# A routed expert stage: gelu in place in PSUM, a token-major second product, and gated rows added to the output by indirect DMA

### Which function is being tuned?

```python
def _token_moe(h, gate_W, gate_b, exp_W1, exp_b1, exp_W2, exp_b2):
    flat = h.reshape(-1, D)                       # 2048 x 256
    logits = flat @ gate_W + gate_b               # 8 experts
    top_v, top_i = jax.lax.top_k(logits, 2)
    w = jax.nn.softmax(top_v, axis=-1)
    w_full = zeros.at[arange(N)[:, None], top_i].add(w)
    for e in range(8):
        mid = gelu(flat @ exp_W1[e] + exp_b1[e])  # 256 -> 1024, exact gelu
        y_e = mid @ exp_W2[e] + exp_b2[e]         # 1024 -> 256
        out = out + w_full[:, e:e + 1] * y_e
x = x + _token_moe(layernorm(x), ...)
```

### What was edited?

Gelu writes its result back into the PSUM bank that the first product filled, and `dh` and `dl` are made from PSUM; the four banks are held until `dl` is done. The layer norm's scaled rows (`xf`) also stay in PSUM. The second product takes `dh` and `dl` as the stationary operand, so that its result has tokens on the partitions and isn't turned back. Each row in DRAM carries 4 more numbers (its token's number and gates), each expert has a region of 2048 rows of its own, and all of them are filled once in the latents phase. `X` is stored to the output ahead of the units; each unit's gated rows are added to it by two indirect DMAs with an add. The combine phase and the second buffer go away (their lines aren't shown in the diff). GpSimd splits weights in halves, ahead of its loop over the units' scatters. The routing's running sums take fewer steps.

```diff
+
+                fill = kv["fill"]
+                act.dma_start(fill["tile"][:, :, :], io["fill"]).then_inc(dump_in, 16)
                 act.wait_ge(x_in[C - 1], 16)
-                act.wait_ge(zero_set, 1)
-                for dram in kv["zeros"][:2]:
-                    act.dma_start(dram.rearrange("(p j) d -> p j d", p=P),
-                                  kv["zeros"][2][:, :].unsqueeze(1).to_broadcast([P, SLOTS // P, D])).then_inc(kv["zeros"][3], 16)
+                act.wait_ge(dump_in, 16)
+                rows = fill["rows"][0:E * REGION, :].rearrange("(n j p) d -> j p n d", j=2, p=P)
+                for j in range(2):
+                    act.dma_start(rows[j], fill["tile"][:, j, :].unsqueeze(1).to_broadcast([P, E * REGION // UT, ROWW])).then_inc(fill["done"], 16)
...
-                dve.tensor_scalar(tokens[:, n, :], h1[p][:, :], mv[2][:, p, 0:1], rs[2][:, p:p + 1],
+                dve.tensor_scalar(tokens[:, n, 0:D], h1[p][:, :], mv[2][:, p, 0:1], rs[2][:, p:p + 1],
...
-            for e in range(E):
-                link(dve.tensor_tensor(cumf[:, e + 2:e + 3], cumf[:, e + 1:e + 2], units[:, e:e + 1], ALU.add))
-            link(dve.tensor_copy(cum[:, :], cumf[:, :]))
-            link(dve.tensor_tensor(slot[:, :, :], run[:, 0:GRP, :], ps[:, 0:P].rearrange("p (g e) -> p g e", e=E), ALU.add))
-            link(dve.scalar_tensor_tensor(slot[:, :, :], cumf[:, 1:E + 1].unsqueeze(1).to_broadcast([P, GRP, E]), float(UT),
-                                          slot[:, :, :], ALU.mult, ALU.add))
+            link(dve.tensor_tensor(slot[:, :, :], run[0][:, 0:GRP, :], ps[:, 0:P].rearrange("p (g e) -> p g e", e=E), ALU.add))
+            link(dve.tensor_tensor(slot[:, :, :], slot[:, :, :], regions[:, :].unsqueeze(1).to_broadcast([P, GRP, E]), ALU.add))
...
+            sy.dma_start(out[0:REGION, :].rearrange("(g p) d -> p g d", p=P), X[:, :, :]).then_inc(s["kept"], 16)
+
+            def load(unit):
+                sy.dma_start(xs[:, :, :], rows[bass.ds(unit * UT, UT), :].rearrange("(j p) d -> p j d", p=P)).then_inc(s["x_in"], 16)
+
+            def expert(e, p, first, end):
+                shift = entry(sy, e + E + 2, E * REGION // UT - 1)
+                with sy.Fori(first, end) as u:
+                    sy.wait_ge(s["turned"], u + 1)
+                    sy.wait_ge(s["ahead"], u + 1)
+                    load(u + shift)
...
+            def scatter():
+                for j in range(2):
+                    pool.indirect_dma_start(out, bass.IndirectOffsetOnAxis(lot[:, j:j + 1], 0), yr[:, j, :], None,
+                                            compute_op=ALU.add).then_inc(s["added"], 16)
...
+            pool.wait_ge(keep["filled"], 48)
             for k in range(2):
                 for g in range(GRP):
                     pool.indirect_dma_start(rows, bass.IndirectOffsetOnAxis(pos[:, k, g:g + 1], 0),
                                             tokens[:, g, :], None).then_inc(s["copied"], 16)
             pool.wait_ge(s["nought"], 1)
+            pool.wait_ge(s["primed"], 2)
+            pool.wait_ge(s["kept"], 16)
+            scatter()
+            pool.tensor_tensor(gap[:, :], nought[:, :], nought[:, :], ALU.add).then_inc(s["gap"], 1)
+            for n in ("w1l", "w2l"):
+                pool.wait_ge(s[n], 1)
...
+            def split(i, e):
+                p, part = e % 2, raws[i][e % 2].shape[1] // 2
+                pool.wait_ge(w_in[i][p], 16 * (e // 2 + 1))
+                for c in range(2):
+                    r = slice(c * part, (c + 1) * part)
+                    shape = [P, part, raws[i][p].shape[2]]
+                    pool.tensor_tensor(highs[i][p][:, r, :], raws[i][p][:, r, :],
+                                       nought[:, :].unsqueeze(2).to_broadcast(shape), ALU.add).then_inc(s[("w1h", "w2h")[i]], 1)
+                for c in range(2):
+                    r = slice(c * part, (c + 1) * part)
+                    pool.wait_ge(s[("w1h", "w2h")[i]], 2 * e + c)
+                    pool.tensor_tensor(lows[i][p][:, r, :], raws[i][p][:, r, :], highs[i][p][:, r, :].bitcast(F32),
+                                       ALU.subtract).then_inc(s[("w1l", "w2l")[i]], 1)
+
             for e in range(E):
-                p = e % 2
+                first, end = entry(pool, e + 1), entry(pool, e + 2)
                 for i in range(2):
-                    if e:
-                        pool.wait_ge(w_in[i][p], 16 * (e // 2 + 1))
-                        if i == 0 and e >= 2:
-                            pool.wait_ge(s["down"], entry(pool, e) + 1)
-
-                        pool.tensor_tensor(highs[i][p][:, :, :], raws[i][p][:, :, :],
-                                           nought[:, :].unsqueeze(2).to_broadcast(list(raws[i][p].shape)),
-                                           ALU.add).then_inc(s[("w1h", "w2h")[i]], 1)
-                        low_part(pool, i, e, p)
+                    if e < E - 1:
+                        if i == 0 and e >= 1:
+                            pool.wait_ge(s["down"], first + 1)
+                        split(i, e + 1)
                     if e < E - 2:
-                        pool.wait_ge(s[("w1l", "w2l")[i]], e + 1)
-                        load(pool, i, e + 2, p)
+                        pool.wait_ge(s[("w1l", "w2l")[i]], 2 * e + 1)
+                        load_weights(pool, i, e + 2, e % 2)
+                with pool.Fori(first, end) as u:
+                    pool.wait_ge(s["lot"], u + 1)
+                    pool.wait_ge(s["yr"], 2 * u + 2)
+                    pool.wait_ge(s["added"], 32 * u + 32)
+                    pool.wait_ge(s["gap"], u + 1)
+                    pool.tensor_tensor(gap[:, :], nought[:, :], nought[:, :], ALU.add).then_inc(s["gap"], 1)
+                    scatter()
...
+            def turn_out(u):
+                act.wait_ge(s["turned"], u + 2)
+                for k in range(2):
+                    x = psX[:, UT * k:UT * k + UT]
+                    act.activation(x, x, ACT.Identity, bias=ln2[:, 1, k:k + 1], scale=ln2[:, 0, k:k + 1]).then_inc(s["xf"], 1)
+                act.wait_ge(s["xf"], 2 * (u + 1))
+                act.activation(xh[:, :, :], psX[:, :].rearrange("p (k t) -> p k t", k=2), ACT.Copy).then_inc(s["xh"], 1)
...
                         act.wait_ge(s["up"], 8 * u + f + 1)
-                        if f < 2:
-                            act.wait_ge(s["unit_hid"], u + 1)
-                        else:
-                            act.wait_ge(s["lo"], 8 * u + f - 1)
-                        act.activation(mid[f % 2][:, :], ps1[f % 4][:, 0:UT], ACT.Gelu, bias=be[p][:, f:f + 1]).then_inc(s["gelu"], 1)
+                        m = ps1[f % 4][:, 0:UT]
+                        act.activation(m, m, ACT.Gelu, bias=be[p][:, f:f + 1]).then_inc(s["gelu"], 1)
                     turn_out(u + 1)
-                    act.wait_ge(s["down"], u + 2)
-                    act.wait_ge(s["yturned"], u + 1)
-                    for k in range(2):
-                        act.activation(yT[:, k, :], ps2[:, UT * k:UT * k + UT], ACT.Identity,
-                                       bias=be[p][:, FT + k:FT + k + 1]).then_inc(s["yT"], 1)
...
+                    act.wait_ge(s["ysum"], u + 2)
+                    act.wait_ge(s["gate"], u + 1)
+                    act.wait_ge(s["added"], 32 * u + 32)
+                    for j in range(2):
+                        act.activation(yr[:, j, :], ysum[:, j, :], ACT.Copy, scale=gate[:, j:j + 1]).then_inc(s["yr"], 1)
...
+            def look_ahead(u):
+                dve.wait_ge(s["x_in"], 16 * u + 16)
+                dve.tensor_copy(ahead[:, :, :], xs[:, :, D:ROWW]).then_inc(s["ahead"], 1)
 
             def x_low(u):
                 dve.wait_ge(s["xh"], u + 1)
-                dve.tensor_tensor(xl[:, :, :], xf[:, :, :], xh[:, :, :].bitcast(F32), ALU.subtract).then_inc(s["xl"], 1)
-
-            def row_out(u):
-                dve.wait_ge(s["yturned"], u + 1)
-                dve.wait_ge(s["stored"], 16 * (u + 1))
-                dve.tensor_copy(yr[:, :, :], psR[:, :].rearrange("p (j d) -> p j d", j=2)).then_inc(s["yrow"], 1)
+                dve.tensor_tensor(xl[:, :, :], psX[:, :].rearrange("p (k t) -> p k t", k=2), xh[:, :, :].bitcast(F32),
+                                  ALU.subtract).then_inc(s["xl"], 1)
 
             def expert(e, p, first, end):
                 with dve.Fori(first, end) as u:
                     for f in range(FT):
+                        m = ps1[f % 4][:, 0:UT]
                         dve.wait_ge(s["gelu"], 8 * u + f + 1)
-                        dve.tensor_copy(dh[:, f, :], mid[f % 2][:, :]).then_inc(s["hi"], 1)
+                        dve.tensor_copy(dh[:, f, :], m).then_inc(s["hi"], 1)
                         dve.wait_ge(s["hi"], 8 * u + f + 1)
-                        dve.tensor_tensor(dl[:, f, :], mid[f % 2][:, :], dh[:, f, :].bitcast(F32), ALU.subtract).then_inc(s["lo"], 1)
-                    dve.wait_ge(s["lo"], 8 * u + 8)
```

(213 more changed lines are left out.)

63 lines of the change are left out of this document (24 added, 39 removed).

### What did one profiled run look like?

The page is one execution under the profiler, slowest core; times in us unless marked ns, Lnnn a source line. Parts: engine busy times, 40 slices in busy tenths (PEclk is TensorE's granted clock), DMA queues, the critical chain, the costliest instruction groups (busy, mean ns, idle before and its releaser), DMA issues. The chain is left out here.

```text
span 1735.0 us, 29759 instructions
## 1 busy us (share of the span) xinstructions
PE 1374.4 (79%) x9318; PEld 1198.7 (69%) x9319; DVE 1203.1 (69%) x2892; ACT 777.9 (45%) x2062; POOL 702.7 (40%) x589
## 2 busy tenths in 40 slices
PE   2869999999999999985777868989901879877770
PEld 1657888888888888864566657888801869877770
DVE  5459999999999999944544348787640755676643
ACT  1336656666656665642654523333311346443340
POOL 2134444444444444422334444444348440343306
PEclk9989999999999999996888977676655889978895
DMA  9411001100010011001000000000034321121014
GB/s 325 147 35 36 28 27 29 32 27 27 27 34 27 27 30 31 23 24 55 1 1 1 1 1 1 1 0 0 1 134 153 104 79 36 61 97 36 25 42 140
DMA packets 52246, 82.71 MB, mean 48 GB/s; under 512 B 7328, under 2 KB 36960, under 8 KB 50144
## 3 DMA queue, kind: packets, MB, share of 16 engines
q1 hardware_dynamic: 32176, 41.34, 8.0%
q0 software_dynamic: 5376, 25.17, 4.2%
q10 hardware_dynamic: 14640, 15.53, 2.6%
HBM read 54.43 MB, written 27.59 MB: 47 GB/s over the span
## 5 line engine op out<-in xcount | busy, mean ns | idle before, releaser
L370 POOL TENSOR_TENSOR a_K<-a_r 128x512 f32<-128x512 f32 x128 | 174.6, 1364 | 239.8 <-DVE a_r L446 239.8
L27 PE MATMUL a_psK<-a_xh,wkh 128*128 128x256 f32 x512 | 159.0, 311 | 1.4 <-DVE a_xl L427 1.4
L1991 DVE CAST e_dh<-e_mid 128x256 fp32r<-128x256 f32 x168 | 82.9, 493 | 109.8 <-ACT e_mid L1946 109.8
L27 PE MATMUL e_ps<-e_xh,e_w1h 128*128 128x256 f32 x336 | 101.6, 302 | 65.9 <-ACT e_mid L1946 60.8
L29 PE MATMUL a_psK<-a_xh,wkl 128*128 128x256 f32 x512 | 145.9, 285 | 0.0
L28 PE MATMUL a_psK<-a_xl,wkh 128*128 128x256 f32 x512 | 145.6, 284 | 0.0
L633 PE MATMUL a_psS<-a_K,a_Q 128*128 128x289 f32 x512 | 138.2, 411 | 1.9 <-POOL a_K L370 1.9
L1946 ACT ACTIVATE e_mid<-e_ps,e_be 128x256 f32<-128x256 f32 x168 | 78.1, 475 | 109.0 <-DVE e_dl L1993 98.6
L412 DVE SCALAR_TENSOR_TENSOR a_cen<-a_C,a_mv,gb 128x256 f32<-128x256 f32 x128 | 119.5, 975 | 0.0
L1993 DVE TENSOR_TENSOR e_dl<-e_mid,e_dh 128x256 fp32r<-128x256 f32 x168 | 113.1, 673 | 5.7
L27 PEld LDWEIGHTS e_ps<-e_xh,e_w1h 128*128 128x128 f32 x336 | 66.6, 198 | 71.9 <-ACT e_mid L1946 64.2
(11 more groups left out here) (293 smaller groups left out, 4322.9 us busy)
## 6 DMA issues: line engine op xcount, KB each, us to landing
a_C<-in_ctx SPq DMA_DIRECT2D x64, 256.0 KB, 2.7
e_w<-in_e_w POOLq DMA_DIRECT2D x16, 1024.0 KB, 5.2
token_rows<-zero ACTq DMA_DIRECT2D x1, 6400.0 KB, 25.4
expert_rows<-zero ACTq DMA_DIRECT2D x1, 6400.0 KB, 45.0
expert_rows<-e_yr SPq DMA_DIRECT2D x23, 256.0 KB, 2.2
e_xs<-token_rows SPq DMA_DIRECT2D x22, 256.0 KB, 2.7
a_xt<-tail_values SPq DMA_DIRECT2D x64, 33.0 KB
X<-in_x SPq DMA_DIRECT2D x4, 512.0 KB, 7.7
```

What stands on the lines that cost most here:

```text
L27: eng.matmul(out, a[0], b[0], start=start, stop=False)
L370: pool.tensor_tensor(K[j % 2][:, 2 * G:2 * G + 2, 0:256], r1[G][:, :, :], r2[G][:, :, :], ALU.add).then_inc(s["keys"], 1)
L1991: dve.tensor_copy(dh[:, f, :], mid[f % 2][:, :]).then_inc(s["hi"], 1)
```

### How fast was the old version?

| | value |
|---|---|
| median of three runs | 1734.79 us |
| profiled execution, its time / its span | 1736.85 us / 1735.0 us |
| mean granted TensorE clock of that execution, as a share of 2.4 GHz | 0.866 |
| busy: PE, VectorE (DVE), ScalarE (ACT), GpSimd (POOL) | 1374.4, 1203.1, 777.9, 702.7 us |
| first expert matmuls / first gather of the combine phase | in the slice from 1330 us / 1688.2 us |
| `dh` cast, line 1991, 168 times: shortest, median, longest | 278, 294, 4624 ns |
| GpSimd's high part of the weights, line 1926, twice an expert: mean | 3595 ns (`w1h`) |
| bytes that DMA moved over the span | 82.71 MB |

### Did it help?

New time over old: 1.0082, so slower.

The changed kernel takes 1751.77 us (median of 7 runs, 1746.38 to 1754.18); the kernel before took 1736.21 us on the same chip, also as a median of 7. The ratio of the two is estimated at 1.0082, with a 95% interval of 1.0063 to 1.0101: the change makes the kernel slower by 0.8%. The profiled execution has a span of 1751.1 us, against 1735.0 us before.

The account below looks back on a forecast made before the run. The prediction took 21 expert units at 13.1 us each, TensorE's 12.2 us plus gating and output sum, so the stage falls from 352 to 310 us. Sum: 1735 - 42 - 46 + 8 - 3 + 4 = 1656 us, range 1612 to 1695.

Parts of the forecast that it names:

- the price of a unit: Expert units: PSUM casts, gating and output sum ahead of gelu give 13.1 us a unit, 275 us for 21.
- The hold: Expert units: VectorE's SBUF-to-SBUF split stands 4.68 us beside GpSimd's instruction; TensorE idles 60.8 us; splitting from PSUM should escape.
- The wider fill: Start of the kernel: filling wider regions may cost 4 us.
- The scatter behind the split: Expert units: VectorE awaits the first unit's scatter behind GpSimd's weight split, some 5 us for six experts, 30 us.
- The combine phase and the routing: After the units, combine's 46 us fall away against about 8 us for last gating and scatter; routing loses about 3.
- The feared side: Expert units: adding DMA landing over 12 us means 17 us or more each, end near 1745 us; slower: 0.03.
- the scatters and the clock: Expert units: 30 us of waits for scatters over six experts, and 5 us for the clock behind them.

### Why was the prediction wrong?

Forecast were 1656 us and a clear gain; measured were 1751.77 us, 0.8% slower than before. Two small edits of the changed kernel (the small fill issued ahead of the large ones, and the rows' extra numbers kept in PSUM) bring it to 1674.89 us, 3.5% faster than before. The main cause of the slowdown is thus two costs that the prediction priced at 4 us and at nothing. A third, smaller, is the price of a unit.

- **The hold moved to another instruction (50 us).** The step was: VectorE's instructions on the hidden rows stand behind GpSimd's weight split because they go from SBUF to SBUF, a copy from PSUM shows no such hold, so the change escapes it. The mechanism was right for those instructions: the longest `dl` split took 426 ns where one in the kernel before took 4.68 us. But the change brings new small instructions that stay within SBUF, which pick out the row's number and gates, and puts them ahead of the next unit's row split. The prediction put these at nothing. One cast of 128 x 2 numbers took up to 13.8 us, and 77.0 us over its 21 executions; TensorE waited 55.9 us behind six of them, and 13.2 us behind a copy of the same numbers ahead of the first unit. Together that is more than it had waited behind gelu before (60.8 us). With these numbers in PSUM the longest cast took 160 ns and the kernel 1701.79 us. The Trainium skill (SBUF — State Buffer, "Who interferes with whom") says that copies and casts of VectorE can enter a mode that takes a port pair shared with GpSimd, that whoever issues first has the pair for the whole instruction while the other fully blocks, and that the order of issue and not the shape decides who blocks. The trace agrees: the small cast, issued into GpSimd's split, stood 13.65 us; which mode it was in, no run shows. The trace shows more: the cast was held not by one instruction but through what was left of a run of eight half-matrix instructions, until GpSimd stopped at 1697.2 us.
- **The wider fill (32 us instead of 4).** The step was "filling wider regions at the start may cost 4". It stands there without a row behind it. What counted was the engine that issues: ScalarE did not go on until its third fill, whose issue took 25.25 us, had been issued behind 17 MB, and the start of the cross attention moved from 101.0 to 133.0 us. With the small fill issued first, the bytes unchanged, it was 108.5 us and the kernel took 1727.35 us.
- **The unit's own price was too low (13.9 us instead of 13.1).** The casts were sized well: forecast were 0.85 us for the pair of casts from PSUM, and the medians are 414 and 424 ns. But seven units in a row with no split beside them stand 13.80 to 14.00 us apart, where such units of the kernel before stand 12.3 us apart. The step added 0.9 us to the 12.2 us of a full TensorE, for ScalarE's gating and the output sum ahead of gelu; TensorE waits 1.8 us behind these in each such unit, until the first `dl` is there. Only the last three units are nearer to the forecast, 12.4 and 13.6 us apart.
- **The scatter behind the split was right, but covered.** The forecast had some 5 us for each of six experts, since GpSimd scatters an expert's first unit only after it has split the next one's weights. In the changed kernel the hold came first; with the extra numbers in PSUM VectorE's wait for the scatter stands there, 36.3 us in six waits, the longest 8.5 us. TensorE waits 21.4 us in four of these units.
- **The combine phase and the routing** were sized well: from the last expert matmul to the end 53.4 us became 13.2, a gain of 40.2 us where 38 were forecast, and routing lost 2.8 us where 3 were forecast.
- **The feared side did not come.** The forecast had a slower kernel if the adding DMA took over 12 us to land. It lands in a median of 3.8 us. The kernel was slower for other reasons. The time that the forecast put on this case, near 1745 us, doesn't follow from its 17 us a unit: 21 of them are 357 us, 5 more than before, and its sum then gives 1703.

With both costs away 1674.89 us is still 19 us above the forecast. From the first expert matmul to the end that kernel takes 331.8 us and the kernel before 394.7, a gain of 62.9 us where the forecast had 80. The unit's price makes most of that, by estimate: in this kernel too seven units in a row without a split stand 13.9 us apart (from 1418.13 to 1501.55 us), and 0.8 us over 21 units are 17 us. The rest errs both ways: the last matmul stands 13.2 us before the end where 8 were forecast, and the 20 distances between the units exceed 13.9 us by 26 us in all, where 35 were forecast for the scatters and the clock.

### What carries over to other kernels?

When a change takes VectorE's large instructions out of GpSimd's way, look at every instruction that is left or new on VectorE between two waits of the critical engine: here a hold lasted as long as GpSimd's run of instructions, and a cast of two numbers a partition paid it in full. A DMA is priced by what its issue does to the engine that issues it as well as by its bytes: issue small ones ahead of large ones, and (not tried here) keep large fills off the queue of an engine that is soon needed. A forecast should price each new instruction where it stands in the queue, and not only those that it removes.

### What did the runs show of the hardware?

A 256 KB fill took 25.25 us to issue on ScalarE's queue behind two of 8320 KB, and 0.42 us ahead of them. VectorE's cast within SBUF stayed held from one GpSimd instruction to the next, 13.65 us in one piece, while the cast with its source in PSUM took 0.15 us in the middle of such a split. In the kernel before, with 0.08 us between two instructions of GpSimd, the held cast ended with the first of them. An indirect DMA of 128 rows that adds to the output takes GpSimd 1558 ns (median) and lands in 3.8 us; the indirect scatter of 128 token rows without the add takes 969 ns and lands in 2.7 us.
